# Strassen's seven block products for the r and z input gates of a GRU kernel

**Profiler page.** The page is one execution under the profiler, slowest core; times in us unless marked ns, Lnnn a source line. Parts: engine busy times, 40 slices in busy tenths (PEclk is TensorE's granted clock), DMA queues, the critical chain, the costliest instruction groups (busy, mean ns, idle before and its releaser), DMA issues.

```text
span 678.8 us, 10352 instructions
## 1 busy us (share of the span) xinstructions
PE 670.6 (99%) x3538; PEld 382.0 (56%) x3538; DVE 467.9 (69%) x1078; ACT 115.0 (17%) x243; POOL 188.1 (28%) x230
## 2 busy tenths in 40 slices
PE   8999999999999999999999999999999999999996
PEld 4655565565655655655655655655655656655543
DVE  6666776766766766766666766666766667766775
ACT  5211111111111111111111111111111111111111
POOL 1211231222331322331332322232322233313223
PEclk9999999999999999999999999999999999999999
DMA  9900101111001111011111011111011111011111
GB/s 273 330 10 0 42 7 48 47 46 46 23 23 46 46 46 46 15 31 46 46 46 46 11 35 46 46 46 41 5 46 46 46 46 32 14 48 47 32 31 47
DMA packets 20336, 33.64 MB, mean 50 GB/s; under 512 B 3168, under 2 KB 5600, under 8 KB 20320
## 3 DMA queue, kind: packets, MB, share of 16 engines
q1 hardware_dynamic: 20160, 33.24, 17.6%
q10 hardware_dynamic: 160, 0.20, 0.1%
HBM read 25.03 MB, written 8.39 MB: 49 GB/s over the span
## 4 chain that ended last, share of the span: by engine, by line
PE 97%; DMA 1%; SPq 1%; DVE 1%; issue 0%; ACT 0%; DVEq 0%
PE ps_rz L638 34%; PE ps_gi_rz L617 24%; PE ps_n L645 16%; PE ps_gi_n L617 13%; PE ps_ffn L662 4%; PE ps_hT L625 2%; PE ps_tok L654 1%; DMA wih<-W_ih 1%; SPq L233 1%; PE ps_gi_rz L669 1%; PE ps_ffn L617 0%; PE ps_tok L617 0%; PE ps_gi_n L741 0%; SPq L227 0%; ACT wih_hi L369 0%
## 5 line engine op out<-in xcount | busy, mean ns | idle before, releaser
L638 PE MATMUL ps_rz<-whh,hT 128*64 128x512 f32 x1024 | 233.8, 598 | 0.0
L318 POOL TENSOR_TENSOR zh<-rz,h 128x256 f32<-128x256 f32 x64 | 46.8, 731 | 346.8 <-ACT rz L379 346.8
L638 PEld LDWEIGHTS ps_rz<-whh,hT 128*64 128x64 f32 x1024 | 67.8, 136 | 133.1 <-issue 110.0
L553 DVE TENSOR_TENSOR ps_rz<-ps_rz,gi 128x512 f32<-128x512 f32 x64 | 44.8, 700 | 121.9 <-PE ps_rz L638 121.9
L645 PE MATMUL ps_n<-whh,hT 128*64 128x256 f32 x1024 | 121.4, 379 | 0.0
L645 PEld LDWEIGHTS ps_n<-whh,hT 128*64 128x64 f32 x1024 | 73.5, 137 | 64.3 <-issue 36.6
L617 PE MATMUL ps_gi_rz<-wih_hi,x_hi 128*128 128x512 f32 x240 | 104.6, 436 | 0.0
L617 PE MATMUL ps_gi_rz<-wih_lo,x_hi 128*128 128x512 f32 x240 | 94.0, 392 | 0.0
L617 PE MATMUL ps_gi_rz<-wih_hi,x_lo 128*128 128x512 f32 x240 | 93.8, 391 | 0.0
L435 DVE TENSOR_TENSOR gi<-ps_gi_rz,bias_rzn 64x512 f32<-64x512 f32 x124 | 85.4, 689 | 10.4 <-PE ps_gi_rz L617 8.5
L379 ACT ACTIVATE rz<-ps_rz 128x512 f32<-128x512 f32 x64 | 38.3, 598 | 287.4 <-DVE ps_rz L553 287.4
(11 more groups left out here) (101 smaller groups left out, 624.2 us busy)
## 6 DMA issues: line engine op xcount, KB each, us to landing
x_raw<-x_cols SPq DMA_DIRECT2D x31, 256.0 KB, 2.7
x_tok<-x SPq DMA_DIRECT2D x62, 128.0 KB, 2.8
out<-y_tok SPq DMA_DIRECT2D x61, 128.0 KB, 2.3
wih<-W_ih SPq DMA_DIRECT2D x12, 256.0 KB, 5.2
whh<-W_hh SPq DMA_DIRECT2D x4, 512.0 KB, 8.5
whh<-W_hh SPq DMA_DIRECT2D x4, 256.0 KB, 10.3
bias_rzn<-b_ih SPq DMA_DIRECT2D x2, 192.0 KB, 6.0
bias_hh<-b_hh SPq DMA_DIRECT2D x2, 192.0 KB, 6.7
```

What stands on the lines that cost most here:

```text
L318: pool.tensor_tensor(zh[:], rz[:, HALF:RZ], h[:, s % 2], ALU.mult).then_inc(zh_ready, 1)
L553: dve.tensor_tensor(ps_rz[:], ps_rz[:], gi[:, ps, t2, 0:RZ], ALU.add).then_inc(rz_pre_ready, 1)
L638: last = pe.matmul(ps_rz[half * B:(half + 1) * B, :], hT[:, slot, 2 * j + kh], whh[:, k, half * RZ:(half + 1) * RZ], start=(i == 0), stop= ...
```

**Starting point.**

| | before |
|---|---|
| time, median of 3 | 680.54 us (680.36 to 680.95) |
| profiled execution, its own time | 680.64 us |
| its span in the trace | 678.8 us |
| mean granted TensorE clock | 0.998 |
| TensorE matmul busy | 670.6 us (99%) |
| TensorE weight load busy | 382.0 us (56%) |
| VectorE busy | 467.9 us (69%) |
| ScalarE busy | 115.0 us (17%) |
| GpSimd busy | 188.1 us (28%) |

**Reference program.**

```python
def cell(h, x):                       # W_ih, W_hh: (512, 1536)
    gi = x @ W_ih + b_ih
    gh = h @ W_hh + b_hh
    i_r, i_z, i_n = jnp.split(gi, 3, axis=-1)
    h_r, h_z, h_n = jnp.split(gh, 3, axis=-1)
    r = jax.nn.sigmoid(i_r + h_r)
    z = jax.nn.sigmoid(i_z + h_z)
    n = jnp.tanh(i_n + r * h_n)
    return (1.0 - z) * n + z * h      # for t = 0 .. 63, x[:, t]
hs = scan(cell, cond, x)              # (64, 64, 512)
absmax = jnp.max(jnp.abs(hs), axis=-1, keepdims=True)
scale = jnp.maximum(absmax, 1e-7) / 127.0
q = jnp.clip(jnp.round(hs / scale), -128, 127).astype(jnp.int8)
acc = jnp.einsum('bsk,nk->bsn', q, weight)          # int32
out = x + (acc * scale * w_scale[:, 0] + bias).astype(jnp.float16)
```

**Change tried.** The loop's trips 2 to 13 (of 0 to 15) compute the r and z columns of `gi` for two pairs at once, as a product of 2 by 2 blocks: the rows are the two pairs, the inner dimension is cut into two halves of 256 features, and the columns are the two banks. Winograd's form of Strassen's scheme takes seven block products in place of eight; a block product is two blocks of 128 features with three matmuls each. The n columns (`n1`, `n2`) are computed as before. The combinations of weights (`t_hi`, `t_lo`) are made by POOL and ACT in the first eight steps, out of `wih`, whose space is used again. The combinations of x (`s_hi`, `s_lo`) are made in every trip by POOL and ACT. DVE adds the partial sums: four additions of 128x512 in each trip (`take_p1`, `make_u2`, `make_u3`, `make_v`) are new and POOL makes one (`u2_step`), while the number of takes of 64x512 into `gi` stays eight per trip. The bank `ps_tok` becomes the fourth bank of r and z, and the transposed inverse scales move into `ps_hT`. Other buffers of the tail move into `wih`.

```diff
+    W_FIRST, W_LAST = 2, TRIPS - 3
...
+            def make_t(i):                       # POOL, steps 0 to 3
+                a, b = ((b12, b11), (b22, b11), (b22, b12), (b21, b22))[i]
+                pool.tensor_tensor(t_raw[i], a, b, ALU.subtract).then_inc(t_ready, 1)
...
+            def make_s(p, nth):                  # POOL
+                wait(pool, p3_done, nth)
...
+                pool.tensor_tensor(s_raw[S3], a11, a21, ALU.subtract).then_inc(s_ready, 1)
+                pool.tensor_tensor(s_raw[S1], a21, a22, ALU.add).then_inc(s_ready, 1)
+                pool.tensor_tensor(s_raw[S2], s_raw[S1], a11, ALU.subtract).then_inc(s_ready, 1)
+                pool.tensor_tensor(s_raw[S4], a12, s_raw[S2], ALU.subtract).then_inc(s_ready, 1)
...
+            def wino_work(trip, s):              # POOL, after zh and omz
+                if s == 0:
+                    split_x_lo(2 * trip + 2, 0)
+                    split_s_lo(S3, 4 * nth + 4)
+                    split_s_lo(S2, 4 * nth + 4)
+                elif s == 1:
+                    split_x_lo(2 * trip + 3, 1)
+                    split_s_lo(S1, 4 * nth + 4)
+                elif s == 2:
+                    split_s_lo(S4, 4 * nth + 4)
+                    finish_y(pool, 2 * trip - 2, 0)
+                else:
+                    finish_y(pool, 2 * trip - 1, 1)
+                    make_s(2 * trip + 4, nth + 1)
...
+            def take_rz(bank_, addend, half, ps, t2):      # DVE
+                return dve.tensor_tensor(gi[rows, ps, t2, 0:RZ], bank_[tok], addend[tok], ALU.add)
+            def take_p1(nth):
+                dve.tensor_tensor(p1_sum, ps_gi[0][:], bias_first, ALU.add).then_inc(p1_sum_ready, 1)
+            def make_u2(nth):
+                dve.tensor_tensor(u2, ps_gi[1][:], p1_sum, ALU.add).then_inc(u2_ready, 1)
+            def make_u3(nth):
+                dve.tensor_tensor(u3, ps_gi_d[:], u2, ALU.add).then_inc(u3_ready, 1)
+            def make_v(nth):
+                dve.tensor_tensor(v, ps_gi[2][:], u2_step, ALU.add).then_inc(v_ready, 1)
+            def wino_begin(trip, s):             # DVE, ahead of the ps_rz addition
+                if s == 0:
+                    if after_wino(trip):
+                        make_v(nth - 1)
+                        take_c21(nth - 1)        # waits for p4_done
+                        take_c12(nth - 1)        # waits for p3_done
...
+                    quantize(2 * trip - 2, 0, BODY * trip)
+                elif s == 1:
...
+                    take_n(ps_gi[2], 1, n2_done, nth + 1, n2_taken)
+                    if after_wino(trip):
+                        take_c22(nth - 1)
+                    scale_acc(2 * trip - 2, 0)
+                elif s == 2:
+                    take_p1(nth)
+                    make_u2(nth)
+                    quantize(2 * trip - 1, 1, BODY * trip + 2)
+                    make_u3(nth)
+                else:
+                    take_n(ps_gi[1], 0, n1_done, nth + 1, n1_taken)
+                    take_c11(nth)
+                    scale_acc(2 * trip - 1, 1)
...
+            def product(bank_, a_hi, a_lo, w_hi, w_lo, first, final):      # PE
+                for part, (xs, ws) in enumerate(((a_hi, w_hi), (a_lo, w_hi), (a_hi, w_lo))):
+                    last = pe.matmul(bank_[:], xs, ws, start=(first and part == 0), stop=(final and part == 2))
...
+            def wino_fill(trip, s):              # before the wait for h_ready
+                if s == 0:
+                    ffn_products(2 * trip - 2)
+                    n2(trip)                     # 12 matmuls
+                elif s == 1:
+                    transpose_inv(2 * trip - 1)
+                    p1(trip, 1)                  # one call with c: 3 matmuls
+                    for c in range(2):
+                        p6(trip, c)
+                    p7(trip, 0)
+                elif s == 2:
+                    ffn_products(2 * trip - 1)
+                    for c in range(2):
+                        p2(trip, c)
+                    for c in range(K - 1):
+                        n1(trip, c)
+                else:
+                    transpose_inv(2 * trip)
+                    for c in range(2):
+                        p5(trip, c)
+                    for c in range(2):
+                        p3(trip, c)
+                    p4(trip, 0)
+            def wino_rest(trip, s):              # after transpose_h
+                if s == 0:
+                    p1(trip, 0)
+                elif s == 1:
+                    p7(trip, 1)
+                elif s == 2:
+                    n1(trip, K - 1)
+                else:
+                    p4(trip, 1)
```

More of the change, by code:

```diff
@@ L54, in gru_int8_kernel @@
         ones = sb("ones", [P, P])
+        t_hi = sb("t_hi", [P, 4, 2, RZ], F32R)
+        s_hi = sb("s_hi", [P, 4, 2, P], F32R)
+        t_lo = sb("t_lo", [P, 4, 2, RZ], F32R)
+        s_lo = sb("s_lo", [P, 4, 2, P], F32R)
+        b11, b12 = wih[:, 0:2, 0:RZ], wih[:, 0:2, RZ:N0]
+        b21, b22 = wih[:, 2:4, 0:RZ], wih[:, 2:4, RZ:N0]
+        T1, T2, T3, T4 = range(4)
+        t_raw = [b11, b22, wih[:, 0:2, N0:], b21]
+        S1, S2, S3, S4 = range(4)
+        s_raw = [wih[:, i // 2, RZ + (i % 2) * HALF:RZ + (i % 2 + 1) * HALF].rearrange("p (c n) -> p c n", c=2)
+                 for i in range(4)]
+        bias_first, bias_step = wih[:, 0, N0:], wih[:, 1, N0:]
+        p1_sum = wih[:, 2, RZ:N0]
+        u2, u2_step = wih[:, 2, N0:], wih[:, 3, N0:]
+        u3, v = u2, u2_step
+        tail_x = wih[:, 0, 0:RZ].rearrange("p (i c) -> p i c", i=2)
+        tail_y = wih[:, 1, 0:RZ].rearrange("p (i c) -> p i c", i=2)
+        tail_rounded = wih[:, 2, 0:RZ].rearrange("p (i c) -> p i c", i=2)
+        tail_clipped, tail_acc = wih[:, 3, 0:HALF], wih[:, 3, HALF:RZ]
+        tail_scaled, wscale_half = wih[:, 0, N0:N0 + HALF], wih[:, 0, N0 + HALF:]
+        fbias_half = wih[:, 1, N0:N0 + HALF]
         x_raw = sb("x_raw", [P, 2, K, P])
@@ L72, in gru_int8_kernel @@
         scaled = sb("scaled", [P, K, P])
[L73 removed]
+        rounded = scaled
         q = sb("q", [P, K, P], BF16)
@@ L160, in gru_int8_kernel, with is_wino, after_wino, gi_count @@
         HEADS = [slice(0, B), slice(B, P)]
+        def is_wino(trip):
+            return not isinstance(trip, int) or W_FIRST <= trip <= W_LAST
+        def after_wino(trip):
+            return not isinstance(trip, int) or W_FIRST < trip <= W_LAST + 1
+        def gi_count(p, i):
+            return p + 1 if p < PLAIN else p - (LAST - 1) + PLAIN + (1 if i < 2 else 0)
         def is_pair(p):
@@ L261, in body @@
                 if isinstance(trip, int) and trip == 1:
+                    sp.wait_ge(t_lo_ready, 1)
+                    for vec, tiles in ((b_ih, (bias_first, bias_step)), (b_hh, (u2, u2_step))):
+                        gates = vec.rearrange("(a g h c) -> h a g c", a=1, g=3, h=2)
+                        for half in range(2):
+                            sp.dma_start(tiles[half].rearrange("p (g c) -> p g c", g=2),
+                                         gates[half][:, 0:2].broadcast_to([P, 2, HALF])).then_inc(tok_biases_loaded, 16)
+                if isinstance(trip, int) and trip == W_LAST + 1:
+                    sp.wait_ge(n1_done, W_LAST - W_FIRST + 1)
                     for half, rows in enumerate(HEADS):
@@ L270, in body @@
                             sp.dma_start(tail_x[rows, i], x_steps[T - 2 + i, :, cols]).then_inc(tail_x_loaded, 16)
+                if is_wino(trip):
+                    load_x_tok(2 * trip - 1, 1)
+                    load_x(2 * trip + 4, 0)
+                    load_x(2 * trip + 5, 1)
+                    store_y(2 * trip - 2, 0)
+                    load_x_tok(2 * trip, 0)
+                    store_y(2 * trip - 1, 1)
+                    return
                 for s in range(2):
                     pair = 2 * trip + s
-                    if not (isinstance(trip, int) and pair == 0):
+                    if trip < W_FIRST and pair > 0:
                         load_x(pair + 2, s)
                     load_x_tok(pair - 1, 1 - s)
+                    if pair == 2 * W_FIRST - 1:
+                        load_x(PLAIN, 0)
+                        load_x(PLAIN + 1, 1)
                     store_y(pair - 2, s)
@@ L309, in _, with split_t_lo, add_tok_biases @@
             pool.wait_ge(h0_loaded, 32)
+            def make_t(i):
+                a, b = ((b12, b11), (b22, b11), (b22, b12), (b21, b22))[i]
+                pool.tensor_tensor(t_raw[i], a, b, ALU.subtract).then_inc(t_ready, 1)
+            def split_t_lo(i, nth):
+                pool.wait_ge(t_hi_ready, nth + 1)
+                pool.tensor_tensor(t_lo[:, i], t_raw[i], t_hi[:, i].bitcast(F32), ALU.subtract).then_inc(t_lo_ready, 1)
+            def add_tok_biases():
+                pool.wait_ge(tok_biases_loaded, 64)
+                pool.tensor_tensor(bias_first, bias_first, u2, ALU.add).then_inc(tok_bias_sums, 1)
```

(237 more changed lines are left out.)

95 lines of the change are left out of this document (58 added, 37 removed).

**Predicted.** The prediction took TensorE to bound the kernel where the change acts: 680.5 us less 16.4 us for the removed matmuls is 664.1, and about 0.7 us for occasional waits gives 664.8 us, range 662.8 to 670.0.

**Outcome.** Faster: a run takes 1.5% less time than it did.

| | before | after |
|---|---|---|
| time, median of 4 | 680.53 us (680.36 to 680.95) | 670.41 us (669.67 to 671.89) |
| ratio to before, 95% interval | | 0.9853 (0.9834 to 0.9872) |
| profiled execution, its own time | 680.64 us | 671.89 us |
| its span in the trace | 678.8 us | 668.6 us |

The account below looks back on a forecast made before the run.

Parts of the forecast that it names:

- each of the 72 matmuls removed is worth its full 0.228 us: Every new trip, on TensorE: six matmuls fewer save 1.37 us, over twelve trips 16.4 us, all on the path.
- The step that failed: Step zero: the `ps_rz` addition comes some 0.75 us late, which just uses up the 0.8 us to spare.
- a term for VectorE's added work: Each trip: four additions of 128x512 at 0.70 us, 2.8 us together, free while h precedes the end of TensorE's fill.
- The other tight place: Step one: of 1.6 us to spare, losing six matmuls takes 1.37 us and leaves about 0.2 us.
- The rival: Every trip: VectorE's order becomes the path, 33.6 us come back against 16.4, about 698 us; slower by over 0.2% had 0.05.
- The allowance: Step zero and the transitions: about 0.7 us added for occasional waits.
- the plain sum of 664.1: Whole kernel: 680.5 us less 16.4 us for the removed matmuls, before about 0.7 us for waits.

**Why the prediction was too low.**

The forecast was 664.8 us, at most 670.0; the kernel took 670.4.

**What made the kernel faster.** The forecast that TensorE bounds the loop and that each of the 72 matmuls removed is worth its full 0.228 us held. With six matmuls put back in each trip the kernel took 686.3 us against 670.4 us, 15.9 us for 72 matmuls, or 0.22 us each. That is more than the whole gain of 10.1 us: it comes from those matmuls, and the rest of the change takes part of it back.

**The step that failed.** In step zero of a trip VectorE first takes four parts of `gi` and quantizes, and so comes late to the `ps_rz` addition that opens the gates. The forecast set this lateness, 0.75 us, against 0.8 us to spare before TensorE's fill ends, and took the stretch from that addition to the end of the h addition over from the kernel before, 4.26 us. The lateness was sized well: 0.84 us. The stretch was not: it took 4.64 us. `inv_wide`, which stands inside it, rose from 0.29 to 0.77 us, because GpSimd now splits `x_lo` (1.29 us, 128x512) at the same time. The forecast had a term for VectorE's added work but none for GpSimd's, and gave no reason for leaving it out.

The sum of step zero: from the start of the `ps_rz` products to the addition 3.70 + 0.84 us, then 4.64 us to h, 9.18 us in all, while the fill ends at 8.92 us (304.54 to 313.46). So h came 0.26 us late and the transposes began 0.06 us after it, the hole of 0.32 us. Step zero took 10.31 us between the starts of its products in place of 9.93, 0.38 us in each of twelve trips, which is 4.6 of the 5.6 us by which the forecast was off.

Another size was off, to the safe side. The forecast left itself 0.05 us, and without GpSimd's hold-up h would have been 0.23 us early, as the run with the moved work shows. The reason is that part of the lateness is absorbed: in a step that is on time VectorE stands idle 0.29 us for TensorE's `ps_n` products and the stretch takes 4.42 us; in one that is 0.84 us late this wait is gone and it takes 4.16 us. The 4.26 us of the forecast came from a step whose own addition was already 0.16 us late.

That this is the cause is shown by two runs. With only GpSimd's work of step zero moved away from the gates, VectorE's order untouched and the addition still 0.84 us late, `inv_wide` took 0.29 us, the stretch 4.16 us, and the kernel 665.6 us. With only one take of 0.69 us left out ahead of the `ps_rz` addition (so that `gi` is wrong there), `inv_wide` still took 0.65 us, but the kernel took 665.3 us. With both it took 665.4 us. Either delay alone fits below TensorE's fill; the two together don't. The three times lie within 0.4 us of each other, so either edit removes the same hole and both together gain nothing more.

The Trainium skill says, on the page "SBUF — State Buffer", section "Who interferes with whom", that VectorE and GpSimd share a pair of SBUF ports, that a `tensor_scalar` may use it, and that whoever issues first holds it for its whole instruction while the other blocks. The trace agrees: `inv_wide` began second both times and ended 0.08 us after the GpSimd instruction beside it; it took 0.77 us in step zero and 1.22 us in step two. That the ports are what they contend for, no run here isolates; that GpSimd's work is what holds it up, the run with the moved work shows.

**The other tight place.** Step one was forecast to have about 0.2 us left after losing six matmuls. It had 0.13 us, and no stall.

**The rival.** That VectorE's additions would delay every h in full, for 698 us, did not come true: three of four steps have the room, and the fourth loses 0.38 us and not 2.8.

**The allowance.** 0.7 us was set aside for waits and transitions. Even with the hole in step zero closed, the kernel took 665.3 to 665.6 us, 1.2 to 1.5 us over the plain sum of 664.1. The trips then took 39.70 to 39.73 us where 41.03 - 1.37 = 39.66 us was due, which is 0.5 to 0.8 us of it. Another 0.43 us is a hole in the last step before the first new trip, which all the changed kernels have: GpSimd was still making the combinations of biases when the gates' inputs came, VectorE stood idle 2.27 us for `omz`, the stretch to h took 6.25 us in place of 4.42, and the transposes began 0.66 us after the last matmul of the fill in place of 0.23. No run removed that hole.

**What to carry to other kernels.**

Work that is moved to an engine off the chain must still be laid against what the chain's engines do at that moment. Above all, see which VectorE instructions of the chain could be held up by a GpSimd instruction that works in SBUF beside them, and look for a row whose duration grows though nothing about it changed (`inv_wide`'s mean went from 287 to 863 ns), since such a hold-up was booked here as busy time and not as a wait. When a schedule has room against a threshold, add all delays of one step before judging it: here a lateness of 0.84 us and a stretch of 0.48 us cost 0.38 us together, and removing either was enough. Not all of a delay counts: 0.26 us of the lateness was absorbed by a wait that it replaced. And where added work fills a step to its last tenth of a microsecond, the forecast should keep a share of its chances for a stall there in every trip.

**What the runs showed of the hardware.**

A VectorE multiplication of 128x128 by a per-partition scalar, SBUF to SBUF, took 0.29 us with GpSimd at rest and 0.65 to 1.29 us (over all the changed kernels) when a GpSimd instruction on SBUF had begun before it. The quantizing's `tensor_scalar` of 128x512 showed the same in step two, 0.94 us in place of 0.43:

```profile
325.05 0.94 DVE L755 TENSOR_SCALAR scaled<-scaled 128x512 f32<-128x512 f32 x1
326.03 0.43 DVE L759 TENSOR_SCALAR q<-scaled 128x512 bf16<-128x512 f32 x1
```

Beside it ran GpSimd's `u2_step`:

```profile
324.44 1.28 POOL L430 TENSOR_TENSOR wih<-wih 128x512 f32<-128x512 f32 x1 [1.43 <-DVE wih L650]
```

It ended at 325.72, before the second of the two, which took its usual time. VectorE's additions and multiplications that read one operand from PSUM kept their 0.42 to 0.43 us beside GpSimd's work: in step zero the addition of `gi` (0.43 us from 311.49) ran while GpSimd split `x_lo`, and the last two, 0.42 us each, while it split `s_lo`.

The hold-up also ran the other way. In the last step before the first new trip a GpSimd addition of 128x256 took 0.97 us, where the same line takes 0.73 us in the trips after; it had begun 0.05 us after a VectorE `tensor_scalar` of 128x512, which took its usual 0.43 us:

```profile
104.57 0.43 DVE L755 TENSOR_SCALAR scaled<-scaled 128x512 f32<-128x512 f32 x1
104.62 0.97 POOL L395 TENSOR_TENSOR wih<-x_raw 128x256 f32<-128x256 f32 x1
```
